# The factor 1 + 2^-22 of an FP4 rounding, moved from the reciprocals into the product with the elements

**Profile.** One profiled execution on the slowest core, in us unless ns is written; L12 is line 12 of the kernel. 1 busy time (PEld: TensorE's weight loads), 2 busy tenths in 40 slices (PEclk: granted clock), 3 DMA queues, 4 the chain that ended last, 5 costly groups with the idle time before them and its releaser, 6 DMA issues.

```text
span 800.7 us, 10753 instructions
## 1 busy us (share of the span) xinstructions
PE 718.0 (90%) x3832; PEld 535.9 (67%) x3832; DVE 554.1 (69%) x1065; ACT 448.2 (56%) x579; POOL 218.6 (27%) x208
## 2 busy tenths in 40 slices
PE   2898866999999998989988999988899999989998
PEld 1665422656677665667666777766677789967886
DVE  6979977563597767869798876667554434577883
ACT  3778787565877767877875722354432221244452
POOL 1023000004374653646577454211401000000000
PEclk9999966999999999989998999999999999979999
DMA  9636689867476677657765310201301011200001
GB/s 349 184 137 213 188 271 280 263 203 228 129 227 194 204 229 231 205 189 241 228 211 189 97 41 27 76 19 48 105 15 50 23 40 29 61 1 14 27 27 40
DMA packets 55541, 110.79 MB, mean 138 GB/s; under 512 B 9904, under 2 KB 20560, under 8 KB 55232
## 3 DMA queue, kind: packets, MB, share of 16 engines
q1 hardware_dynamic: 42912, 80.28, 31.4%
q10 hardware_dynamic: 8192, 15.73, 5.9%
q0 software_dynamic: 4384, 14.09, 5.9%
HBM read 92.19 MB, written 17.89 MB: 137 GB/s over the span
## 4 chain that ended last, share of the span: by engine, by line
PE 56%; DVE 19%; ACT 9%; issue 9%; DMA 4%; POOL 1%; ACTq 1%; SPq 1%; DVEq 0%; POOLq 0%
PE bank L1245 15%; PE bank L1247 14%; PE bank L1246 14%; ACT hot L1667 2%; PE bank L1359 2%; DVE x L2034 2%; DMA wide_buf<-in_down_flat 2%; ACT c L1627 2%; DVE bank L1949 2%; PE bank L1557 1%; DVE hot L1923 1%; PE bank L1372 1%; PE bank L1401 1%; DVE stats L1844 1%; ACT w_h L1675 1%
## 5 line engine op out<-in xcount | busy, mean ns | idle before, releaser
L1667 ACT ACTIVATE hot<-rep,levels 128x2048 f16<-128x2048 f16 x94 | 192.9, 2093 | 16.7 <-ACT c L1627 10.6
L1245 PE MATMUL bank<-zt_h,w_h 128*128 128x512 f32 (+1 forms) x232 | 94.8, 409 | 2.2 <-DVE zt_l L2022 2.0
L1247 PE MATMUL bank<-zt_h,w_l 128*128 128x512 f32 (+1 forms) x232 | 92.6, 399 | 0.0
L1246 PE MATMUL bank<-zt_l,w_h 128*128 128x512 f32 (+1 forms) x232 | 92.4, 398 | 0.0
L1245 PE MATMUL bank<-w_h,xq_h 128*128 128x512 f32 (+1 forms) x192 | 73.8, 384 | 2.2 <-ACT xq_l L1759 1.9
L1246 PE MATMUL bank<-w_l,xq_h 128*128 128x512 f32 (+1 forms) x192 | 71.6, 373 | 0.0
L1247 PE MATMUL bank<-w_h,xq_l 128*128 128x512 f32 (+1 forms) x192 | 71.5, 372 | 0.0
L1359 PE MATMUL bank<-hot,diag 128*32 128x512 f16 x856 | 64.7, 421 | 2.5 <-ACT hot L1667 2.5
L2178 POOL TENSOR_TENSOR q_a<-q_a,q_m 128x384 f32<-128x384 f32 (+3 forms) x34 | 35.7, 1051 | 85.1 <-DVE q_m L1808 85.0
L2240 POOL TENSOR_TENSOR at_l<-ztok,at_h 128x512 fp32r<-128x512 f32 x28 | 37.5, 1341 | 56.0 <-ACT at_h L1699 55.9
L1245 PEld LDWEIGHTS bank<-zt_h,w_h 128*128 128x128 f32 (+1 forms) x232 | 44.6, 192 | 12.0 <-DVE zt_l L2022 2.4
(11 more groups left out here) (221 smaller groups left out, 1703.1 us busy)
## 6 DMA issues: line engine op xcount, KB each, us to landing
rep<-codes SPq DMA_DIRECT2D x56, 512.0 KB, 4.7
codes<-c SPq DMA_DIRECT2D x28, 256.0 KB, 5.1
raw<-in_codes_gu_t ACTq DMA_DIRECT2D x14, 512.0 KB, 6.1
sc<-in_scales_gu_t SPq DMA_DIRECT2D x56, 128.0 KB, 3.2
raw<-in_codes_attn_t ACTq DMA_DIRECT2D x7, 512.0 KB, 3.8
raw<-in_codes_down_t ACTq DMA_DIRECT2D x7, 512.0 KB, 7.1
sc<-in_scales_down_t SPq DMA_DIRECT2D x28, 128.0 KB, 3.5
wide_buf<-in_gate_flat SPq DMA_DIRECT2D x5, 512.0 KB, 4.7
```

The costliest lines, as they stand in the source:

```text
L1245: PE.matmul(psum, lh, rh, start=first, stop=False, **kw)
L1246: PE.matmul(psum, lh, rl, start=False, stop=False, **kw)
L1247: return PE.matmul(psum, ll, rh, start=False, stop=last, **kw)
L1667: S.activation(hots[plan.slot[hot_ring(t), (t, m)]][:], codes_in_place(t), ACT.Relu, bias=levels[:, at:at + 1], scale=levels[:, at + 1:at ...
```

**Starting point.**

| what | value |
|---|---|
| median of 3 runs | 804.11 us |
| profiled execution, its own time | 802.01 us |
| its span | 800.7 us |
| PE (TensorE) busy | 718.0 us, 90% |
| DVE (VectorE) busy | 554.1 us, 69%, 1065 instructions |
| ACT (ScalarE) busy | 448.2 us, 56% |
| POOL (GpSimd) busy | 218.6 us, 27% |
| chain that ended last | PE 56%, DVE 19%, ACT 9%, issue 9%, DMA 4%, POOL 1% |

**Task.**

```python
def nvfp4_qdq(x, select_num):
    s = jnp.maximum(jnp.max(jnp.abs(x)) / (448.0 * 6.0), 1e-12)
    xb = (x / s).reshape(x.shape[:-1] + (D // BLOCK, BLOCK))
    sb = jnp.clip(jnp.max(jnp.abs(xb), axis=-1, keepdims=True) / 6.0, 1e-12, 448.0)
    a = xb / sb
    q = jnp.sign(a) * FP4_LEVELS[jnp.digitize(jnp.abs(a), FP4_BOUNDS)]
    dq = (q * sb).reshape(x.shape) * s
    # the last select_num channels are kept as they are
...
xq = nvfp4_qdq(x2[:, up_reorder_index], SEL_UP)
wg = nvfp4_qdq(w_gate[:, up_reorder_index], SEL_UP)
wu = nvfp4_qdq(w_up[:, up_reorder_index], SEL_UP)
h = jax.nn.silu(xq @ wg.T) * (xq @ wu.T)
hq = nvfp4_qdq(h[:, down_reorder_index], SEL_DOWN)
wd = nvfp4_qdq(w_down[:, down_reorder_index], SEL_DOWN)
out = hq @ wd.T * mlp_output_scale
out = out + x2 @ lr_A @ lr_B
```

**Change tried.** The factor is no longer multiplied into the tables of reciprocals (nor into the inverse of the floor that clamps them). The product of elements with reciprocals becomes one `scalar_tensor_tensor`, (elements x factor) x reciprocals.

```diff
--- before.py
+++ after.py
@@ -31,6 +31,7 @@
 EPS = 1e-5
 NF4_SHIFT = 4096.0
 LEAST_LARGE = 1.5 * 2.0 ** 22
+TIES_UP = 1.0 + 2.0 ** -22
 NF4 = np.array([-1.0, -0.6961928009986877, -0.5250730514526367, -0.39491748809814453, -0.28444138169288635,
                 -0.18477343022823334, -0.09105003625154495, 0.0, 0.07958029955625534, 0.16093020141124725,
                 0.24611230194568634, 0.33791524171829224, 0.44070982933044434, 0.5626170039176941,
@@ -1793,13 +1794,6 @@
             steady.wait_ge()
             return V.tensor_scalar(lo, lo, 1e-12, None, ALU.mult)
 
-        def reciprocals(r, c):
-
-            steady.up(V.reciprocal(r, c))
-            steady.wait_ge()
-            steady.up(V.tensor_scalar(r, r, 1.0 + 2.0 ** -22, None, ALU.mult))
-            steady.wait_ge()
-
         def magic(ua, um, nq):
 
             steady.up(V.tensor_scalar(um[:, 0:nq].bitcast(U32), ua[:, 0:nq].bitcast(U32), 0x7F800000, 0x00400000,
@@ -1992,10 +1986,12 @@
                 w3 = STREAM.index((name, c)) // len(CHUNKS)
                 steady.up(V.tensor_scalar(cb, rb, 1.0 / 6.0, gm_lo[0:orow, w3:w3 + 1], ALU.mult, ALU.max))
                 steady.wait_ge()
-                reciprocals(rb, cb)
+                steady.up(V.reciprocal(rb, cb))
+                steady.wait_ge()
                 if name == "down":
                     V.tensor_scalar(cb, cb, mscale[:, o:o + 1], None, ALU.mult)
-                ins = V.tensor_tensor(blocks_of(ua, nq), blocks_of(src, nq), spread_of(rb, orow, nq), ALU.mult)
+                ins = V.scalar_tensor_tensor(blocks_of(ua, nq), blocks_of(src, nq), TIES_UP, spread_of(rb, orow, nq),
+                                             ALU.mult, ALU.mult)
                 if nq == w:
                     ins.then_inc(sem("wread_dve"), 1)
                     dve.wait_ge(*done("dve", "wread", *key))
@@ -2093,7 +2089,8 @@
                 r = rec[:, tiles, cols]
                 steady.up(V.tensor_scalar(r, blk[:, tiles, cols], 1.0 / 6.0, 1e-30, ALU.mult, ALU.max))
                 steady.wait_ge()
-                reciprocals(r, r)
+                steady.up(V.reciprocal(r, r))
+                steady.wait_ge()
             elif kind == "allone":
                 what, = key
                 dve.wait_ge(*done("pe", "allrow", what))
@@ -2106,9 +2103,7 @@
                 dve.wait_ge(*done("pe", "allcol", what))
                 steady.up(least_scale(turn(("all", what))[:, P:P + 1], lo))
                 steady.wait_ge()
-                steady.up(V.reciprocal(inv_lo, lo))
-                steady.wait_ge()
-                V.tensor_scalar(inv_lo, inv_lo, 1.0 + 2.0 ** -22, None, ALU.mult).then_inc(sem("floor_dve"), 1)
+                V.reciprocal(inv_lo, lo).then_inc(sem("floor_dve"), 1)
             elif kind == "scale":
                 what, n0, n1 = key
                 lo, inv_lo = low_of[what]
@@ -2126,8 +2121,8 @@
                     dve.wait_ge(*done("dve", "hfin", key[2], key[1]))
                 for m in vacant("q_tmp", key):
                     dve.wait_ge(*m)
-                V.tensor_tensor(blocks_of(ua, nq), blocks_of(src, nq), spread_of(r, P, nq), ALU.mult).then_inc(
-                    sem("round_dve"), 1)
+                V.scalar_tensor_tensor(blocks_of(ua, nq), blocks_of(src, nq), TIES_UP, spread_of(r, P, nq), ALU.mult,
+                                       ALU.mult).then_inc(sem("round_dve"), 1)
             elif kind == "qturn":
                 src, w, nq, c, r = fp4_source(key)
                 ua, um, _, _ = q_tmp[plan.slot["q_tmp", key]]
```

**Predicted.** Between 200 and 500 us TensorE was taken as nearly always busy, VectorE close behind. A fifth of 12.9 us (2.6 us), half a microsecond at the maxima, less possible waits, gave about 2.2 us less: 801.9 us, range 797.5 to 805.0.

**After the run.** New time over old: 0.9952, so close to no change.

The kernel after the change takes 799.27 us (median of 7 runs, 797.26 to 801.69), the kernel before 802.59 us in 7 runs of the same measurement (801.18 to 804.88). The ratio is 0.9952 with a 95% interval of 0.9932 to 0.9972: 3.3 us less by the medians, 3.9 us by the ratio.

A forecast was written before the change was run, and what follows sets the result against it.

The forecast's parts named there:

- Net: 12.9 us of VectorE's 554: Whole kernel: VectorE loses some 13.6 us with the small multiplications and gains at most 0.7 us from the new product.
- its way to a slower kernel: Weight roundings: long cases move to the next instruction, one-hot tables come 0.5 us later; 806 us, slower by over 0.3%: chance 0.12.
- A fifth of it ends waits: Whole kernel: VectorE holds 19% of the chain, so a fifth of its 12.9 us, 2.6 us, shortens the time.
- Against it stands that a shorter step may simply wait: A shortened VectorE step may wait for the next matmul or GpSimd; no size of its own, total put at 2.2 us.
- Half a microsecond lies in the two global maxima: At the two global maxima nothing else runs ahead, so half a microsecond is gained there.
- The new product costs next to nothing: Some 66 products take one more scalar: 11 ns each on 128x512 (694 against 683), 0.7 us at most.

**Why the forecast of a small gain came out, and which of its steps did not.**

**The measured outcome and its cause.** The change makes the kernel 0.5% faster (799.27 against 802.59 us, ratio 0.9952, interval 0.9932 to 0.9972), because VectorE is a partial bound of the stretch in which the FP4 weights are rounded between the steps of the NF4 layer, and it loses one small dependent instruction in each of 34 tiles there. With the weights' part of the change alone the ratio was 0.9962 (0.9942 to 0.9982), 3.1 us. Chance in the granted clock is not the cause: at mean clocks of 0.951 to 0.959 the median was 802.96 us before and 798.95 us after. Put to the test from both sides: three more such instructions per tile gave a ratio of 1.025, one more 1.0094, and one fewer than after, with the clamp of the scales left out, 0.9864. VectorE's order of work carries the scaling of the NF4 bank for which TensorE waits (12.7 us in the kernel without the clamp, 16.0 in the kernel after, 16.8 in the kernel before, 27.2 with three more), so what is taken from a rounding ahead of it arrives at TensorE in part.

**"Net: 12.9 us of VectorE's 554" was too large.** Of the forecast's 12.9 us (its terms add up to 12.8), 11.6 were busy time and 1.2 gaps between dependent instructions. The busy time fell by 7.4 us (554.1 to 546.7). The forecast took the mean of the removed instruction, 239 to 464 ns by shape, for its price. Its median over the 34 tiles was 179 ns; the rest, some 4.3 us in all, was time in which it stood still until a GpSimd instruction had ended, and much of this waiting went to later instructions with a scalar. The multiplication by the output scale, never above 242 ns before, reached 1166 ns after, and the one-hot tables took 1.4 us more (51.7 and 53.1 us). The row that told it stood in the trace before (shortest/median/longest ns); below it the multiplication by the output scale, before and after:

```profile
L1800 DVE TENSOR_SCALAR q_r<-q_r x34: 174/179/1176, 205.6 to 495.1; 128x24 f32<-128x24 f32 x20, 128x32 f32<-128x32 f32 x8, 128x14 f32<-128x14 f32 x4, 96x24 f32<-96x24 f32 x2
```

```profile
L1997 DVE TENSOR_SCALAR q_c<-q_c,mscale x12: 234/241/242, 410.2 to 496.3; 128x32 f32<-128x32 f32 x8, 128x14 f32<-128x14 f32 x4
```

```profile
L1992 DVE TENSOR_SCALAR q_c<-q_c,mscale x12: 234/242/1166, 412.3 to 496.5; 128x32 f32<-128x32 f32 x8, 128x14 f32<-128x14 f32 x4
```

34 x 0.18 us, the six tables at some 0.21 and the two floors at 0.15 give 7.7 us. The forecast named this move of the long cases only in its way to a slower kernel; it did happen, and it cost a part of the gain, not all of it.

**"A fifth of it ends waits" was too small.** The fifth was VectorE's share of the chain over the whole span (19%). Where the change acts more of it shows: 6.9 us less of VectorE's time in the 34 tiles, gaps included, gave 3.1 us (1.4 to 4.7) by the run of the weights' part alone, about 0.45. In the traces the stretch is shorter by 2.2 us for 5.7 us of busy time, against the mean of three kernels with the multiplication in place, and by another 6.1 us for 10.3 with the clamp left out. A share of the whole chain averages over 307 us at the end where VectorE has 13% of the chain and TensorE 77%, by its pieces added up. In the stretch of the 34 tiles VectorE has 27%, so the right stretch would have helped, but the chain's share was below the measured one even there.

**"Against it stands that a shorter step may simply wait" had no size of its own.** The forecast went from 2.6 + 0.5 = 3.1 us down to 2.2 without a row for the 0.9 us. Measured were 3.3 us by the medians and 3.9 by the ratio. That the forecast of 2.2 us came near is in part luck: the amount was too large and the share too small, in opposite directions (12.9 x 0.2 = 2.6 us against some 6.9 x 0.45 = 3.1 us).

**"Half a microsecond lies in the two global maxima" held, by a narrower way.** Both paths together are 0.38 us shorter. All of it is the multiplication of the inverse floor; the multiplications of the tables beside them were hidden behind TensorE, for which VectorE then waited 0.41 instead of 0.17 us. The change of the activations alone gave a ratio of 0.9975 (0.9955 to 0.9995), 0.4 to 3.6 us less; that its centre is above 0.4 us stays unexplained.

**"The new product costs next to nothing" held.** 682 ns against 683 on 128x512, 557 against 558 on 128x384; with the three-operand form alone the ratio was 1.0014 (0.9994 to 1.0034).

**What stays open.** In the traces the last step, from one more multiplication per tile to three more, lengthens the stretch by 15.2 us for 13.8 us of VectorE's time, a larger share than any step before it; by the times of all executions the difference is smaller and within the intervals. TensorE's rows account for that step: it waits 7.1 us longer for the NF4 bank, 2.2 us for VectorE's sums `x`, 1.1 us for ScalarE's one-hot tables, and it is busy 5.0 us longer for the same 1486 matmuls, at a mean granted clock of 0.95 instead of 0.97. The clock was the higher the lighter VectorE's load was (0.98 with the clamp left out), so a part of what VectorE's time is worth may come through it; what lowered the clock was not traced, and three kernels of the same load differ by 1.7 us in TensorE's busy time. What makes the unchanged first 204 to 209 us vary is open too.

**What to carry to other kernels.**

Price a small instruction by its median in the row with shortest, median and longest, not by busy time over count: what lies between is a wait that will find another instruction. Take the share that ends waits from the stretch in which the change acts, and take it for an estimate: here the chain gave 27% there, and some 45% was measured. Where a doubt remains, add the same instruction once or three times, since an addition shows with 8 to 20 us what a removal hides in 3. And when two traces have the same span, compare them from the first changed instruction on, and compare TensorE's busy time for the same matmuls before a difference of 3 us is put down to the change.

**What the runs showed of the hardware.**

A VectorE multiplication by a scalar with input and output in SBUF did not run beside a GpSimd tensor_tensor: in a tile near 415 us of the kernel before it is recorded as 0.72 us instead of 0.18 and ends 0.04 us behind GpSimd's. In the kernel before, the clamp and the removed multiplication of the weights' tiles began 15 times while a GpSimd tensor_tensor was running, and all 15 ended 0.02 to 0.05 us after it. The reciprocal of the same table (303 ns median, 354 at most) overlapped one 7 times and always ended ahead of it, by 0.34 us or more. The product with one input in PSUM (558 ns median, 686 at most, 682 being its time on the largest shape) was not held either, but this rests on few cases: it began under a GpSimd tensor_tensor once before and twice after, took 0.56 us each time, and ended ahead of it in two of the three.

The Trainium skill, page "SBUF — State Buffer", section "Who interferes with whom", states that VectorE and GpSimd share one pair of ports under an exclusive lock, taken by VectorE in its modes with two ports, which a multiplication by a scalar can enter, or, against a GpSimd instruction that reads SBUF, with two SBUF inputs, and that a VectorE instruction with at most one SBUF input outside those modes does not contend. The traces agree for all three instructions: held up to 1176 ns, and not held beyond 354 and 686 ns.

The traces show besides how the wait moves. It belongs to the place in VectorE's program and not to the instruction: with the held instruction removed, the same 0.72 us, again ending 0.04 us behind GpSimd's, stood on the next one of its kind, and only 0.27 us of the tile were gained.
